# Two residual additions per tile on GpSimd instead of VectorE

**Profiler page.** One profiled execution on the slowest core, in us unless ns is written; L12 is line 12 of the kernel. 1 busy time (PEld: TensorE's weight loads), 2 busy tenths in 40 slices (PEclk: granted clock), 3 DMA queues, 4 the chain that ended last, 5 costly groups with the idle time before them and its releaser, 6 DMA issues.

```text
span 845.6 us, 19948 instructions
## 1 busy us (share of the span) xinstructions
PE 744.0 (88%) x7227; PEld 661.8 (78%) x7227; DVE 621.3 (73%) x1406; ACT 430.0 (51%) x842; POOL 343.7 (41%) x492
## 2 busy tenths in 40 slices
PE   3965699999999999998678888989899898989787
PEld 2555557999999999988677877979888787879777
DVE  3456545788888888887588787888888788887741
ACT  1243415666667575765265464464645454553622
POOL 4000101524334342515457265473737466483504
PEclk9985559999999999999698795998979797998979
DMA  7140303100000000000020000000000000000000
GB/s 203 66 159 1 96 1 104 39 2 2 0 0 0 0 0 0 0 1 2 2 79 2 1 1 2 16 2 1 14 0 14 0 14 0 14 0 0 16 1 29
DMA packets 11188, 18.62 MB, mean 22 GB/s; under 512 B 2010, under 2 KB 9150, under 8 KB 11140
## 3 DMA queue, kind: packets, MB, share of 16 engines
q1 hardware_dynamic: 11140, 17.98, 6.9%
HBM read 15.59 MB, written 2.36 MB: 21 GB/s over the span
## 4 chain that ended last, share of the span: by engine, by line
PE 67%; DVE 17%; issue 6%; ACT 5%; DMA 2%; POOL 2%; DVEq 1%; SPq 0%; POOLq 0%; ACTq 0%
PE bankM L971 15%; PE bankF L797 11%; PE bankM L956 7%; PE bankB L893 6%; PE bankF L881 5%; PE bankM L813 3%; PE bankB L797 3%; PE bankB L803 3%; PE bankB L919 3%; PE bankB L900 3%; DVE qT L1390 2%; PE bankF L822 2%; PE bankM L966 2%; PE bankF L803 1%; DVE os L1447 1%
## 5 line engine op out<-in xcount | busy, mean ns | idle before, releaser
L956 PE MATMUL bankM<-y2T,W 128*128 128x256 f32 x1008 | 152.6, 293 | 4.4 <-ACT gl L603 4.1
L956 PEld LDWEIGHTS bankM<-y2T,W 128*128 128x128 f32 x1008 | 130.3, 191 | 7.1 <-ACT gl L603 5.5
L370 POOL TENSOR_SCALAR ve<-mv 128x1 f32<-128x1 f32 x64 | 17.9, 280 | 262.4 <-DVE mv L1289 261.2
L395 POOL TENSOR_TENSOR hl<-gl,hh 128x256 fp32r<-128x256 f32 x144 | 109.0, 757 | 12.0
L797 PE MATMUL bankF<-Wqkv,yT 128*128 128x288 f32 x672 | 105.4, 312 | 7.5 <-DVE yT L1325 7.5
L971 PE MATMUL bankM<-W2h,hh 128*128 128x288 f32 x288 | 108.5, 377 | 0.0
L797 PEld LDWEIGHTS bankF<-Wqkv,yT 128*128 128x128 f32 x672 | 98.9, 203 | 8.6 <-issue 8.6
L881 PE MATMUL bankF<-ident,qks 128*128 128x128 f32 x512 | 76.8, 286 | 23.5 <-DVE qks L1379 10.3
L971 PE MATMUL bankM<-W2l,hh 128*128 128x288 f32 x288 | 93.7, 325 | 0.0
L971 PE MATMUL bankM<-W2h,hl 128*128 128x288 f32 x288 | 93.2, 324 | 0.0
L379 POOL TENSOR_TENSOR rq<-s,half 128x32 f32<-128x32 f32 x16 | 89.3, 5582 | 1.3
(11 more groups left out here) (133 smaller groups left out, 1600.9 us busy)
## 6 DMA issues: line engine op xcount, KB each, us to landing
rawC<-in_L_cond_w_dram SPq DMA_DIRECT2D x2, 1296.0 KB
X<-in_x_dram SPq DMA_DIRECT2D x4, 576.0 KB, 7.7
rawA<-in_L_cond_w_dram SPq DMA_DIRECT2D x4, 576.0 KB
out_dram<-X SPq DMA_DIRECT2D x16, 144.0 KB, 1.8
X<-in_L_cond_ada_w_dram SPq DMA_DIRECT2D x2, 648.0 KB
rawA<-in_L_cond_w_mod_dram SPq DMA_DIRECT2D x2, 648.0 KB
rawA<-in_L_cond_qkv_w_dram SPq DMA_DIRECT2D x2, 432.0 KB
rawA<-in_L_cond_w_dram SPq DMA_DIRECT2D x6, 144.0 KB
```

The costliest lines, as they stand in the source:

```text
L395: pool.tensor_tensor(hl[:, c, :], gl[:, c % 3, :], hh[:, c, :].bitcast(F32), ALU.subtract)\
L956: i = pe.matmul(bM[:, c % 2, 0:2 * P], W1[:, a, c * P:(c + 1) * P], y2T[:, b, :], start=(n == 0), stop=(n == len(PASSES) - 1))
```

**Old kernel.**

| | us |
|---|---|
| median of 3 runs | 851.61 |
| lowest and highest | 839.0, 851.77 |
| span of the profiled execution | 845.6 |
| TensorE matmul busy | 744.0 (88%) |
| VectorE busy | 621.3 (73%) |
| GpSimd busy | 343.7 (41%) |
| TensorE waiting for VectorE's qT (L1390), in all | 9.4, 15 times |
| chain of waits, by engine | PE 67%, DVE 17%, issue 6%, ACT 5% |
| a pair in layer 0, 284 to 323 us: PE, DVE, POOL busy; clock | 38.42, 32.39, 14.71 of 39.00; 1.00 |
| a pair in layer 1, 640.7 to 688.7 us: the same | 44.30, 40.02, 27.00 of 48.00; 0.89 |

**Computes.**

```python
y = _modulate(_layer_norm(x), m0, m1)
x = x + m2 * _attention(y, qkv_w, qkv_b, out_w, out_b)
y = _modulate(_layer_norm(x), m3, m4)
y = jax.nn.gelu(y @ w1 + b1, approximate=True)
x = x + m5 * (y @ w2 + b2)
```

**Change tried.** The two additions of each tile are taken out of VectorE's program and put into GpSimd's: add_attention ahead of row_scale for the second norm, add_mlp at the end of slot_1b, of slot_2b and of last. The multiplications stay on VectorE, at the same places; the one with tmp now waits for the addition of the tile before. moments_two still waits for the semaphore resid, which GpSimd now raises. GpSimd's loops compute five more register values per pass.

```diff
--- before.py
+++ after.py
@@ -395,6 +395,18 @@
             pool.tensor_tensor(hl[:, c, :], gl[:, c % 3, :], hh[:, c, :].bitcast(F32), ALU.subtract)\
                 .then_inc(h_lo[c], 1)
 
+        def add_attention(s, l, j):
+            t = t_of(s, j)
+            x = X[:, bass.ds(at(col(s, l, j)), D)]
+            pool.wait_ge(S["gated"], at(t + 1))
+            pool.tensor_tensor(x, x, tmp[:, :], ALU.add).then_inc(S["resid"], 1)
+
+        def add_mlp(s, l, j):
+            u = t_of(s, j) - 2
+            x = X[:, bass.ds(at(col(s, l, j - 2)), D)]
+            pool.wait_ge(S["gated2"], at(u + 1))
+            pool.tensor_tensor(x, x, tmp2[:, :], ALU.add).then_inc(S["resid2"], 1)
+
         def slot_1a(s, back, layout, entry, mlp):
             t = t_of(s, 0)
             row_scale(t + 2, 0, S["eps1"], S["rstd1"], S["aggr"])
@@ -405,6 +417,7 @@
                 hidden(s, 2)
                 hidden(s, 5)
                 hidden(s, 4)
+            add_attention(s, back, 0)
             row_scale(t, 1, S["eps2"], S["rstd2"], S["aggr2"])
             value_mid(t + 2, 0)
             if mlp is not None:
@@ -417,8 +430,12 @@
         def slot_1b(s, back, layout, entry, mlp):
             t = t_of(s, 0)
             row_scale(t + 3, 0, S["eps1"], S["rstd1"], S["aggr"])
+            add_attention(s, back, 1)
             row_scale(t + 1, 1, S["eps2"], S["rstd2"], S["aggr2"])
             value_mid(t + 3, 1)
+            if mlp is not None:
+                add_mlp(s, mlp, 0)
+                add_mlp(s, mlp, 1)
 
         def slot_2a(s, back, layout, entry, mlp):
             t = t_of(s, 0)
@@ -444,16 +462,22 @@
             if entry is not None:
                 row_scale(t + 3, 0, S["eps1"], S["rstd1"], S["aggr"])
                 value_mid(t + 3, 1)
+            add_attention(s, back, 1)
             row_scale(t + 1, 1, S["eps2"], S["rstd2"], S["aggr2"])
             if entry is not None:
                 head_scale(t + 3 - TILES, 1)
+            add_mlp(s, mlp, 0)
+            add_mlp(s, mlp, 1)
 
         def last(s):
             for c in range(MC):
                 hidden(s, c)
+            add_mlp(s, 1, 0)
+            add_mlp(s, 1, 1)
 
         def wanted(l):
-            return [(1, 0), (2, -2), (2, 0), (2, 1), (2, 2), (2, 3), (2, 4)] + [(2, n - TILES) for n in (3, 4)] * l
+            cols = [(2 * D, (j - TILES * l) * D) for j in (-2, -1, 0, 1)]
+            return cols + [(2, -1), (1, 0), (2, -2), (2, 0), (2, 1), (2, 2), (2, 3), (2, 4)] + [(2, n - TILES) for n in (3, 4)] * l
 
         pool.wait_ge(S["consts"], 1)
         row_scale(0, 0, S["eps1"], S["rstd1"], S["aggr"])
@@ -1453,21 +1477,16 @@
 
         def add_attention(s, l, j):
             t = t_of(s, j)
-            x = X[:, bass.ds(at(col(s, l, j)), D)]
             dve.wait_ge(S["proj_mm"], at(t + 1))
+            previous(dve, S["resid"], t)
             dve.tensor_tensor(tmp[:, :], bB[:, 2, 0:D], gate1[:, :], ALU.mult).then_inc(S["gated"], 1)
-            dve.wait_ge(S["gated"], at(t + 1))
-            dve.tensor_tensor(x, x, tmp[:, :], ALU.add).then_inc(S["resid"], 1)
 
         def add_mlp(s, l, j):
             u = t_of(s, j) - 2
-            x = X[:, bass.ds(at(col(s, l, j - 2)), D)]
             dve.wait_ge(S["gate2_out"], at(u + 1))
             dve.wait_ge(S["out_mm"], at(u + 1))
             previous(dve, S["resid2"], u)
             dve.tensor_tensor(tmp2[:, :], bM[:, j, 0:D], gate2[:, j, :], ALU.mult).then_inc(S["gated2"], 1)
-            dve.wait_ge(S["gated2"], at(u + 1))
-            dve.tensor_tensor(x, x, tmp2[:, :], ALU.add).then_inc(S["resid2"], 1)
 
         def slot_1a(s, back, layout, entry, mlp):
             t = t_of(s, 0)
```

**Outcome.**

| | before | changed |
|---|---|---|
| median, us | 850.95 (4 runs) | 878.49 (4 runs) |
| lowest and highest | 839.0, 851.77 | 870.76, 881.69 |
| span of the profiled execution (its own time) | 845.6 (not given) | 876.4 (878.48) |

The account below looks back on a forecast made before the run. Layer 0 was taken as TensorE-bound, layer 1 as chained through VectorE for some 10 us per 48.0 us pair. Layer 1 first halves +18 and +2, layer 0 -2, last addition +0.5: about +18.5, predicting 869 us, range 855 to 881.

Parts of the forecast that it names:

- The rival: Anywhere in the kernel: each GpSimd addition costs 0.8 us and a semaphore on either side, whatever its order; no chance given.
- GpSimd's order decides: First half of layer 1 pairs: addition behind hidden(6) and value_mid delays qT and TensorE, +2.6 us; seven pairs 18, last 2.
- An addition takes 0.82 us on GpSimd: Each moved addition: estimated 0.82 us, scaled from 0.73 for 256 columns to 288, plus about 0.1 of semaphore either side.
- Layer 0 gains 2 us in all: Layer 0 pairs: boundary gains up to 0.5 us, first half gives back about 0.3 waiting for hidden(4); together -2 us.
- the sum: Whole kernel: the predicted effects added together, about +18.5 us.
- The end of a layer 1 pair loses 0.5 us and its second half gains as much: Layer 1 pair end: first MLP addition waits for the 5.69 us power, about 0.5 us; VectorE gains that in second attention half.
- The last addition costs 0.5 us: End of the kernel: the final addition on GpSimd adds 0.5 us.

**Why the direction and the mechanism were right and the size was not.**

The main cause of the outcome, 878.49 us against 850.95: in the first half of a layer 1 pair GpSimd reached the attention addition only after a split of a hidden chunk (hidden(6)) and the middle part of v, 2.5 us after its operand was ready. VectorE works in order and had the second norm's statistics, which need the sum, ahead of its copy of qT, so it stood for 3.1 us, and TensorE, whose transposes need qT, for 3.15 in place of 0.60 us. Seven of the eight first halves grew by 2.2 to 4.3 us; that of the second pair did not (its qT came only 1.7 us later, and its half-clock stretch was 3.4 us shorter), and the eight together grew by 21.8. Two separate breaks of that chain show it, measured against 846.65 us of the kernel before in the same series. With the addition moved ahead of the two GpSimd instructions the kernel took 853.26 us, 1.0083 of the kernel before. With the addition left late and only VectorE's copy of qT put ahead of the statistics it took 851.91 us, 0.9998; a part of that can be a gain of the new order itself, which was not tried on the kernel before. The rival, a price per addition on GpSimd, is ruled out as the main cause: the 32 MLP additions alone on GpSimd gave 0.9983, the 32 attention additions alone 1.0336. Of the 4.15%, 0.8% (0.3 to 1.4) stayed with the addition moved ahead.

Point by point:

- GpSimd's order decides, by 2.6 us a pair in layer 1, 18 us for seven pairs and 2 for the last: right as a mechanism and near in size. The starts of the attention products move by 21.8 us in those halves, 17.5 in the first seven (2.5 on average, from -0.2 to 3.9) and 4.3 in the last. The last was taken as cheaper for having no middle part of v; but GpSimd stood 2.17 us for hidden(6)'s chunk there, the addition began 2.6 us after its product all the same, and TensorE waited 2.65 us for qT in place of 0.26.
- An addition takes 0.82 us on GpSimd: right, 0.80 to 0.82. That is 1.7 to 1.8 times the 0.46 us that it took on VectorE.
- Layer 0 gains 2 us in all, up to 0.5 a pair at the boundary less 0.3 in the first half: wrong. Each part was there, but they cancel: the MLP additions alone gained 0.4 us a pair, the attention additions alone lost 0.5, and with both moved the drift from tile 2 to tile 12 was +0.5 us in all. Around the change of layers (tiles 12 to 16) another 2.3 us was lost, for which the sum had no term; the version with the addition moved forward loses the same 2.3 there, the MLP additions alone lose 1.5, the attention additions alone 1.0. At tile 16, the first of layer 1, the changed kernel was 3.9 us late, but starts up to 1.8 us apart at tile 0 from one execution to another are in such a number.
- The end of a layer 1 pair loses 0.5 us and its second half gains as much: wrong by 2.9 us over the seven steps. The loss goes with the MLP additions, the first of which stands behind the 5.69 us power: with them alone on GpSimd these steps lost 2.4 us, with the attention additions alone they gained 0.6.
- The last addition costs 0.5 us: too small. The stretch after the last attention product grew by 2.3 us. TensorE waited 2.07 us for the second norm in place of 1.69, and the matmuls after it ran at half clock (0.50 granted from 850.5 to 853.7 us), 0.44 us each where they had taken 0.29 to 0.30.
- TensorE's granted clock, for which the sum had no term: its mean fell from 0.889 to 0.879, and TensorE's busy time for the same matmuls rose by 10.7 us. In the pair read closely the clock fell to 0.50 about 0.5 us after the end of the new wait of 3.15 us, ahead of 16 matmuls of scores that then took 3.46 in place of 1.95 us. Much of that is given back, as the low stretch had fallen on other matmuls before: with the wait longer by 2.55 us that half grew by 2.86.

The failing step is thus the smaller terms of the sum, taken at about -1.5 us together (layer 0 -2, the boundaries of layer 1 nothing, the last addition 0.5), which measured about 9.1: 3.9 up to the first tile of layer 1, 2.9 at the boundaries and 2.3 at the end. The two traces differ by 30.8 us of span where the sum had 18.5, and of the 12.3 missing about 5.9 are layer 0 and the change of layers (+3.9 for -2), 1.8 the layer 1 first halves (21.8 for 20), 2.9 the boundaries and 1.8 the end. The median of 878.49 lay inside the range of 855 to 881, but by the ratio the kernel moved 4.15%, twice the 2.04% from the 851.61 then known to the predicted 869 (the sum itself made 870.1); by medians it moved 27.5 us for 17.4. Why the change of layers lost 2.3 us stays open, as does what the slower clock costs apart from the wait that comes before it.

**What to carry to other kernels.**

Before work moves to an idle engine, write down what stands ahead of it there and when that becomes ready, and what stands behind its result on the engine that it leaves: here the 32 MLP additions, each about 0.35 us longer than on VectorE (0.81 against 0.46), cost nothing that could be measured, and a place 2.5 us too late took the kernel from 1.0083 to 1.0415 of its old time. Either end can be mended without giving up the move, by taking the work ahead of what waits for something else, or by taking out from behind it what doesn't need its result. Small terms of opposite sign need an uncertainty of their own, and a forecast for a new wait of TensorE should ask which matmuls then run at half clock: here 16 of them took 3.46 us behind the wait, at 0.50, and 1.95 before the change, at 1.00.

**What the runs showed of the hardware.**

- The granted TensorE clock changed within a pair: after a stretch of 3.50 us with 0.41 us of work it was at half about 0.5 us after work had resumed, and stayed there for 13.7 us, in place of 10.2 before the change.
- A power of 32 columns on GpSimd took 5.69 us, seven times an addition of 288 columns (0.80). With the MLP additions alone on GpSimd and the first of a pair behind that power, VectorE stood for 1.89 us.
- From the end of VectorE's product to the start of GpSimd's addition, with the addition moved ahead so that GpSimd was free, there were 0.18 to 0.19 us in five of the eight first halves of layer 1 and 0.07 to 0.09 in the others. From the addition's end to the statistics there were 0.19 in the pair read closely and 0.09 in the first. The sum had taken 0.1 for either.
